# Layer 1's down product as three fp32r products, with the activations rounded and split in the same step

### Which function is being tuned?

```python
# layer 0: one expert per sequence
up, gate = x @ wu.T + bu, x @ wg.T + bg          # 128 -> 256
x = x + (silu(up) * gate) @ wd.T + bd            # 256 -> 128
# layer 1: the two best experts, weighed, and a shared MLP
for g, u, d, we in (expert1, expert2, shared):   # 128 -> 512 -> 128
    out += we * ((gelu(x @ g) * (x @ u)) @ d)
x = x + out
```

### What was edited?

The down product of layer 1 becomes three fp32r products per 128 hidden units. For that the down weights are rounded (ACT; DVE for the shared ones) and their remainders taken (POOL), and in each step gelu times up is written back over its up bank in PSUM, rounded there by ACT (`round_h`) and its remainder taken by DVE (`rest_h`). The up banks become three; the third is had by letting layer 0's down product use layer 0's up bank, for which `up0` waits for `x1_done`. The gelu and the product of a step, made one step ahead before, now stand in their own step, with the side work (layer 0's tanh, sigmoid, silu, product; weight rounding; residuals) between them and the rounding or the remainder. Layer 0's sigmoid, the copies of its biases and the remainder of x1 go from DVE to POOL, the rounding of x1 from DVE to ACT. The core of the diff:

```diff
-PS_RING = 2
+GATE_RING = 2
+UP_RING = 3
 LAG = 2
 AHEAD = 2
-assert STEPS % H_RING == 0 and STEPS % PS_RING == 0
-
-UP_AT, TANH_AT, SIGMOID_AT, SILU_AT, PRODUCT_AT, ROUND_AT, REST_AT, DOWN_AT = 1, 2, 2, 3, 4, 5, 5, 5
-
-RESIDUAL_AT, X_HI_AT, X_LO_AT = 0, 1, 2
-BIAS_AT = 1
+assert STEPS % H_RING == 0 and STEPS % GATE_RING == 0 and STEPS % UP_RING == 0
+
+UP_AT, TANH_AT, SIGMOID_AT, SILU_AT, PRODUCT_AT, ROUND_AT, REST_AT, DOWN_AT = 0, 3, 3, 4, 5, 5, 5, 5
+
+RESIDUAL_AT, X_HI_AT, X_LO_AT = 1, 4, 4
+BIAS_AT = 2
 
 W0_AT = {0: 0, 2: 1}
 
-W1_AT = {3: (1, 0, 1), 4: (2, 0, 1)}
+W1_AT = {0: (1, 1, 0), 2: (2, 1, 0), 3: (1, 0, 1), 5: (2, 0, 1)}
...
-        w1_hi = [sb(f"w1_hi{k}", [P, DOWN1], F32R) for k in range(MLPS)]
-        w1_lo = [sb(f"w1_lo{k}", [P, DOWN1], F32R) for k in range(MLPS)]
+        w1_hi = [sb(f"w1_hi{k}", [P, W1], F32R) for k in range(MLPS)]
+        w1_lo = [sb(f"w1_lo{k}", [P, W1], F32R) for k in range(MLPS)]
...
-        h = [sb(f"h1_{r}", [P, HALF * S]) for r in range(H_RING)]
+        h_end = sb("h1_end", [P, HALF * S])
+        h_hi = [sb(f"h1_hi{r}", [P, HALF * S], F32R) for r in range(H_RING)]
+        h_lo = [sb(f"h1_lo{r}", [P, HALF * S], F32R) for r in range(H_RING)]
...
-        gate1_ps = [ps(f"gate1_ps{r}") for r in range(PS_RING)]
-        up1_ps = [ps(f"up1_ps{r}") for r in range(PS_RING)]
+        gate1_ps = [ps(f"gate1_ps{r}") for r in range(GATE_RING)]
+        up1_ps = [ps(f"up1_ps{r}") for r in range(UP_RING)]
         out1_ps = ps("out1_ps")
-        up0_ps, gate0_ps, out0_ps = ps("up0_ps"), ps("gate0_ps"), ps("out0_ps")
+        up0_ps, gate0_ps = ps("up0_ps"), ps("gate0_ps")
+        out0_ps = up0_ps
...
+            return (gate1_ps[1], up1_ps[2]) if slot0(b) else (up0_ps, gate0_ps)
+
+        def h_at(s, parts):
+
+            return h_end if parts > 1 else up1_ps[s % UP_RING]
+
+        def h0_at(b):
+
+            return h0_first[b] if b < AHEAD else gate0_ps
...
                 nc.gpsimd.tensor_tensor(w1_lo[k][:, lo:hi], w1_raw[k][odd][:, lo:hi], w1_hi[k][:, lo:hi].bitcast(F32),
-                                        ALU.subtract).then_inc(w1_split[k], 1)
+                                        ALU.subtract).then_inc(w1_split[k][n], 1)
...
-            def layer1(b, odd, first=False, with0=True, last=False, last_x=False):
-
-                pieces = b * len(W1_AT) + len(W1_AT)
+            def copy_bias(b, odd):
+
+                pool.wait_ge(w0_loaded[odd], loaded(b, odd))
+                pool.wait_ge(x1_done, b)
+                nc.gpsimd.tensor_copy(bias0[0][:, :], w0_raw[odd][:, BIAS0:DOWN0]).then_inc(bias0_ready, 1)
+                nc.gpsimd.tensor_scalar(half_bup0[0][:, :], w0_raw[odd][:, BIAS0:BIAS0 + C0], 0.5, None,
+                                        ALU.mult).then_inc(bias0_ready, 1)
+
+            def sigmoid(b):
+
+                pool.wait_ge(tanh0_done, b - AHEAD + 1)
+                nc.gpsimd.tensor_scalar(sigmoid0[:, :], tanh0[:, :], 0.5, 0.5, ALU.mult, ALU.add
+                                        ).then_inc(sigmoid0_done, 1)
+
+            def rest_x1(b):
+                pool.wait_ge(x1_hi_done, b + 1)
+                nc.gpsimd.tensor_tensor(row(x1_lo, b), row(x1, b), row(x1_hi, b).bitcast(F32),
+                                        ALU.subtract).then_inc(x1_lo_done, 1)
+
+            def layer1(b, odd, first=False, with0=True, last=False, last_x=False, residual=True):
+
+                pieces = (b + 1) * len(W1_AT) - 1
                 for s in range(STEPS):
-                    if s in W1_AT and not last:
+                    if s == SIGMOID_AT and with0:
+                        sigmoid(b + AHEAD)
+                    if s in W1_AT and not (first and s == 0):
                         k, n, ahead = W1_AT[s]
-                        rest_w1(k, n, pieces + sorted(W1_AT).index(s) + 1, (odd + ahead) % 2)
+                        if not ahead or not last:
+                            rest_w1(k, n, pieces + sorted(W1_AT).index(s), (odd + ahead) % 2)
                     if s in W0_AT and with0 and not (first and s == 0):
                         rest_w0(W0_AT[s], b * 2 + AHEAD + W0_AT[s] + 1, odd)
+                    if s == BIAS_AT and with0:
+                        copy_bias(b + AHEAD, odd)
+                    if s == X_LO_AT and residual:
+                        rest_x1(b + 1)
...
+            rest_shared(2)
+            rest_w1(1, 1, 2, 0)
             rest_w0(0, AHEAD + 1, 0)
-            rest_w1(2, 0, 2, 0)
+            rest_w1(2, 0, 3, 0)
...
                 if not first:
-                    act.wait_ge(up1_ready, (b - 1) * STEPS + 2 * (k + 1))
+                    act.wait_ge((up1_ready, down_done)[n], (b - 1) * STEPS + 2 * (k + 1))
                 nc.scalar.copy(w1_hi[k][:, lo:hi], w1_raw[k][odd][:, lo:hi]).then_inc(w1_hi_done, 1)
...
-            def layer1(b, odd, first=False, with0=True, last=False, last_x=False):
+            def round_h(n, s, parts=1):
+
+                for i, cols in enumerate(split(parts)):
+                    act.wait_ge(h_done, n + 1 + i)
+                    nc.scalar.copy(h_hi[s % H_RING][:, cols], h_at(s, parts)[:, cols]).then_inc(h_hi_done, 1)
+
+            def round_x1(b):
+                act.wait_ge(x1_done, b + 1)
+                nc.scalar.copy(row(x1_hi, b), row(x1, b)).then_inc(x1_hi_done, 1)
+
+            def layer1(b, odd, first=False, with0=True, last=False, last_x=False, residual=True):
 
                 for s in range(STEPS):
-                    if last and s == STEPS - 2:
-                        gelu(b * STEPS + s + 1, s + 1, HALF)
-                    elif not last or s < STEPS - 1:
-                        gelu(b * STEPS + s + 1, (s + 1) % STEPS)
+                    parts = HALF if last and s == STEPS - 1 else 1
+                    gelu(b * STEPS + s, s, parts)
                     if first and s == 0:
                         round_w0(AHEAD, 0, 0)
-                    if s == ROUND_AT and with0:
-                        round_h0(b + AHEAD)
-                    if first and s == 1:
-                        round_w1(0, 0, 2, 0, first=True)
-                    elif s in W1_AT and not last:
+                    if s == TANH_AT and with0:
+                        half_tanh(b + AHEAD)
+                    if s in W1_AT and not (first and s == 0):
                         k, n, ahead = W1_AT[s]
-                        round_w1(b + ahead, (odd + ahead) % 2, k, n)
+                        if not ahead or not last:
+                            round_w1(b + ahead, (odd + ahead) % 2, k, n, first=first and not ahead)
                     if s in W0_AT and with0 and not (first and s == 0):
                         round_w0(b + AHEAD, odd, W0_AT[s])
-                    if s == TANH_AT and with0:
-                        half_tanh(b + AHEAD)
+                    if s == X_HI_AT and residual:
+                        round_x1(b + 1)
                     if first and 0 < s < STEPS - 1:
                         round_x(EARLY_X + s - 1)
                     if last_x and s == 0:
                         round_x(B - 1)
+                    round_h(b * STEPS + s, s, parts)
+                    if s == ROUND_AT and with0:
+                        round_h0(b + AHEAD)
 
...
-            gelu(0, 0)
             round_h0_first(1)
+            round_w1(0, 0, 1, 1, first=True)
+            round_w1(0, 0, 2, 0, first=True)
...
+            def round_shared(n):
+                lo, hi = SHARED_PIECES[n]
+                dve.wait_ge(shared_loaded[n], 16)
+                nc.vector.tensor_copy(w1_hi[0][:, lo:hi], w1_raw[0][0][:, lo:hi]).then_inc(shared_hi_done[n], 1)
...
-                    up = up1_ps[s % PS_RING][:, cols]
+                    up = up1_ps[s % UP_RING][:, cols]
                     if k:
-                        ins = nc.vector.scalar_tensor_tensor(h[r][:, cols], gelu_h[r][:, cols],
+                        ins = nc.vector.scalar_tensor_tensor(h_at(s, parts)[:, cols], gelu_h[r][:, cols],
                                                              mix[:, bass.ds(b * TOP_K + k - 1, 1)], up,
                                                              ALU.mult, ALU.mult)
                     else:
-                        ins = nc.vector.tensor_tensor(h[r][:, cols], gelu_h[r][:, cols], up, ALU.mult)
+                        ins = nc.vector.tensor_tensor(h_at(s, parts)[:, cols], gelu_h[r][:, cols], up, ALU.mult)
                     ins.then_inc(h_done, 1)
+
+            def rest_h(n, s, parts=1):
+                r = s % H_RING
+                for i, cols in enumerate(split(parts)):
+                    dve.wait_ge(h_hi_done, n + 1 + i)
+                    nc.vector.tensor_tensor(h_lo[r][:, cols], h_at(s, parts)[:, cols], h_hi[r][:, cols].bitcast(F32),
+                                            ALU.subtract).then_inc(h_lo_done, 1)
...
@@ -591,48 +651,37 @@
             def layer1(b, odd, first=False, residual=True, with0=True, last=False):
 
                 for s in range(STEPS):
```

(124 more changed lines are left out.)

1 line of the change is left out of this document (removed).

### What does the profiler show before the change?

The page is one execution under the profiler, slowest core; times in us unless marked ns, Lnnn a source line. Parts: engine busy times, 40 slices in busy tenths (PEclk is TensorE's granted clock), DMA queues, the critical chain, the costliest instruction groups (busy, mean ns, idle before and its releaser), DMA issues.

```text
span 144.8 us, 2587 instructions
## 1 busy us (share of the span) xinstructions
PE 135.1 (93%) x929; PEld 127.3 (88%) x929; DVE 85.8 (59%) x182; ACT 69.1 (48%) x119; POOL 59.0 (41%) x41
## 2 busy tenths in 40 slices
PE   5838769999999999999999999999999999999992
PEld 4537569999999999999999999999999999999991
DVE  1699887966944766358564674476535855325231
ACT  3276936478334761465426733466146521742310
POOL 0029423849912663249320960276524800570000
PEclk9987977999999999999999999999999999999999
DMA  1697798000553055602770087206520386001001
GB/s 64 203 238 270 262 395 365 32 0 0 217 192 142 2 187 165 229 3 27 247 298 13 0 253 229 102 0 205 169 103 0 42 231 233 5 0 36 0 0 36
DMA packets 5772, 18.82 MB, mean 130 GB/s; under 512 B 769, under 2 KB 2049, under 8 KB 5761
## 3 DMA queue, kind: packets, MB, share of 16 engines
q1 hardware_dynamic: 5616, 18.27, 37.5%
q10 hardware_dynamic: 144, 0.39, 0.7%
HBM read 17.62 MB, written 1.05 MB: 129 GB/s over the span
## 4 chain that ended last, share of the span: by engine, by line
PE 85%; DVE 7%; DMA 5%; issue 1%; SPq 0%
PE out_ps L753 29%; PE gate_ps L647 9%; PE gate_ps L651 9%; PE gate_ps L648 9%; PE up_ps L647 9%; PE up_ps L648 9%; PE up_ps L651 9%; DMA cond_sb<-cond 3%; DMA w_raw<-w 2%; DVE x_lo L569 2%; PE out_ps L651 2%; PE out_ps L648 1%; PE out_ps L647 1%; DVE w_hi L505 1%; DVE top_i L471 1%
## 5 line engine op out<-in xcount | busy, mean ns | idle before, releaser
L404 ACT ACTIVATE gelu_h<-gate_ps 128x512 f32<-128x512 f32 (+1 forms) x49 | 28.8, 589 | 53.4 <-PE gate_ps L651 53.2
L297 POOL TENSOR_TENSOR w_lo<-w_raw,w_hi 128x1024 fp32r<-128x1024 f32 x16 | 38.2, 2386 | 31.9 <-ACT w_hi L365 31.1
L753 PE MATMUL out_ps<-h,w_raw 128*128 128x256 f32 x192 | 48.9, 378 | 0.0
L580 DVE SCALAR_TENSOR_TENSOR h<-gelu_h,mix,up_ps 128x512 f32<-128x512 f32 (+1 forms) x33 | 24.0, 731 | 29.5 <-PE up_ps L651 28.0
L647 PE MATMUL gate_ps<-x_hi,w_hi 128*128 128x256 f32 x110 | 37.7, 343 | 0.5 <-DVE w_lo L507 0.5
L753 PEld LDWEIGHTS out_ps<-h,w_raw 128*128 128x128 f32 x192 | 32.8, 189 | 2.7
L647 PE MATMUL up_ps<-x_hi,w_hi 128*128 128x256 f32 x110 | 32.2, 293 | 0.0
L648 PE MATMUL gate_ps<-x_hi,w_lo 128*128 128x256 f32 x110 | 31.3, 284 | 0.0
L651 PE MATMUL gate_ps<-x_lo,w_hi 128*128 128x256 f32 x110 | 31.2, 284 | 0.0
L648 PE MATMUL up_ps<-x_hi,w_lo 128*128 128x256 f32 x110 | 31.0, 282 | 0.0
L651 PE MATMUL up_ps<-x_lo,w_hi 128*128 128x256 f32 x110 | 31.0, 282 | 0.0
(11 more groups left out here) (78 smaller groups left out, 124.0 us busy)
## 6 DMA issues: line engine op xcount, KB each, us to landing
w_raw<-w SPq DMA_DIRECT2D x16, 768.0 KB, 4.6
w_raw<-w SPq DMA_DIRECT2D x6, 386.5 KB, 4.4
out_t<-x SPq DMA_DIRECT2D x8, 128.0 KB, 4.5
w_raw<-shared SPq DMA_DIRECT2D x3, 256.0 KB, 4.8
x<-x_t SPq DMA_DIRECT2D x1, 640.0 KB, 7.0
w_raw<-w SPq DMA_DIRECT2D x2, 258.5 KB, 2.9
x<-x_t ACTq DMA_DIRECT2D x1, 384.0 KB, 4.4
w_raw<-w SPq DMA_DIRECT2D x2, 128.0 KB, 2.9
```

Source lines behind the costliest of these rows:

```text
L297: nc.gpsimd.tensor_tensor(w1_lo[k][:, lo:hi], w1_raw[k][odd][:, lo:hi], w1_hi[k][:, lo:hi].bitcast(F32), ALU.subtract).then_inc(w1_split[k ...
L404: nc.scalar.activation(gelu_h[s % H_RING][:, cols], gate1_ps[s % PS_RING][:, cols], ACT.Gelu_apprx_tanh).then_inc(gelu_done, 1)
L580: ins = nc.vector.scalar_tensor_tensor(h[r][:, cols], gelu_h[r][:, cols], mix[:, bass.ds(b * TOP_K + k - 1, 1)], up, ALU.mult, ALU.mult)
L753: last = nc.tensor.matmul(out1_ps[:, 0:S], raw[:, lo:lo + D], chunk(h[r], c), start=s == 0 and c == 0, stop=s == STEPS - 1 and c == HALF - 1)
```

### How fast was the old version?

| what | before |
|---|---|
| median of 3 runs | 145.49 us (145.35 to 145.57) |
| the profiled execution's own time | 146.6 us |
| its span in the trace | 144.8 us |
| PE busy | 135.1 us, 93% |
| DVE busy | 85.8 us, 59% |
| ACT busy | 69.1 us, 48% |
| POOL busy | 59.0 us, 41% |
| PE's share of the chain that ended last | 85%, of it 29% in the down product of layer 1 |

### Did it help?

New time over old: 1.0243, so slower.

The changed kernel takes 148.99 us (median of 8 runs, 148.83 to 149.45), the kernel before 145.49 us (145.35 to 145.89): ratio 1.0243, 95% interval 1.0229 to 1.0257. It is slower by 3.5 us.

What follows compares the result with a forecast made beforehand. The prediction took TensorE to bound the kernel in layer 1's steps: 145.5 us less 8.4 saved, plus 2.3 (0.8 behind the last step, 1.5 for first sequence and stalls), gave 139.4 us, 8 in 10 between 136.8 and 143.2 us.

Steps and rivals of the forecast that it cites:

- 1.5 us for the first sequence and single stalls: In the first sequence, with more rounding ahead of the first gelu, and for single stalls: 1.5 us added to the time.
- more rounding ahead of the first gelu: A stall in the first sequence, counted within the 1.5 us added there, with no size of its own.
- The saving of 8.4 us in 48 steps: Layer 1's down product: 0.69 us as six fp32r products, 0.865 us before; saves 0.175 us a step, 8.4 us in all.
- The loop of product, rounding and remainder: Between ACT and DVE in layer 1's steps: about 2.1 us a loop, as long as TensorE's step.
- The tail: Behind the last step: 0.8 us added for the rounding and remainder there.
- The prediction's own way to a slower kernel: In some layer 1 steps side work and loop don't overlap, about 2.5 us each; ends at 147 us; slower 0.11.

### Why the prediction missed

The forecast was 139.4 us, 6.1 us faster; measured were 148.99 us, 3.5 us slower. It was a sum of three terms, and one of them decided the sign.

**The main cause.** In the first sequence the changed kernel loses 8.25 us, counted at the first gate product of its fifth step of layer 1 (29.97 us before, 38.22 us after), up to which both kernels have made the same products. Before the change the three small operations of the routing weights on DVE stood behind the second product of gelu and up, when the first down product had its input. The change no longer makes the product one step ahead, so they now stand between the first product and its new remainder, and TensorE waits for that remainder. GpSimd works in one piece from 21.1 to 28.2 us (remainders of down weights, which the change gave it, and behind them one of 2.35 us for gate and up weights, which before began only after the routing weights), and beside it the three operations on 16 numbers per partition last 3.65 us; before they took 1.18 us, and 0.17 us each with GpSimd idle. TensorE waits 3.5 us, then 1.3 us more for x1, the output of layer 0, and between 27.6 and 37.8 us its granted clock is at half. With the routing weights moved to a gap of DVE alone, the kernel took 144.14 us (ratio to before 0.9924, 0.9895 to 0.9954); with GpSimd's long operation held back alone and DVE's order unchanged, 146.57 us; with the residual that makes x1 one step earlier alone, 146.95 us. With the clock kept up by products of zeros in the waits alone it took 147.59 us. These parts aren't independent: a shorter wait also leaves less half clock, so they don't add up.

**The block.** The `tensor_scalar` on 128x16 began 0.11 us behind GpSimd's operation of 2.35 us, took 2.27 us and ended 0.03 us after it; it took 0.17 us when GpSimd was idle. The remainder of the step, with one input in PSUM and one in SBUF, took 0.69 us in all sequences beside a GpSimd that was busy 62% of the span. In "SBUF — State Buffer", section "Who interferes with whom", the Trainium skill says that VectorE and GpSimd share a pair of SBUF ports, that VectorE contends for it in a 2-port mode (which `tensor_scalar` can enter) or, with a GpSimd that reads SBUF, when it has two SBUF inputs, that whoever issues first then holds the pair for its whole instruction while the other blocks, and that VectorE with at most one SBUF input outside those modes doesn't contend. The trace agrees with both halves, in the 2.27 us and in the 0.69 us; which mode the `tensor_scalar` ran in isn't to be seen in it.

**The step that failed: 1.5 us for the first sequence and single stalls, where 8.25 us were lost.** The prediction didn't lay out DVE's order in step 0 of the first sequence, where the diff puts the remainder behind the routing weights, and it gave DVE's operations the durations of the product from 40 us on, 0.75 us. There were two hints in the kernel before: at its start a remainder of 128x256 from two SBUF inputs took 2.51 us, from 16.78 us on, against 0.6 us in the middle; and from 40 us on layer 0's remainder of 128x512 from two SBUF inputs took 1.20 us on average. The stall that the prediction did name, more rounding ahead of the first gelu, was there: TensorE waited 0.7 us for the gelu. It doesn't show at the third step's gate (23.34 us before, 23.20 us after), as the kernel before ran at half clock just ahead of it, from 19.8 to 23.2 us, and the changed one at full; that is luck. Beside GpSimd's work the remainder of layer 0's h, next ahead on DVE, took longer too (two operations, 2.51 us, 0.76 us before), and the first product started at 23.98 us, 0.9 us after its gelu was done.

**The saving of 8.4 us in 48 steps: right in kind, mis-sized.** The prediction took 0.175 us off each step for the cheaper down product. A step in the last sequence is 2.08 us, 2.07 were forecast. But over the 44 steps from that gate product on to the last up product 5.07 us came back, where 44 x 0.175 = 7.7 us were counted. About 1.8 us of the difference are spacings of over 0.2 us between products, 13 of them and nearly all where the next sequence waits for the x1 remainder from GpSimd; the other 0.8 us were not taken apart; the remaining products start 0.116 us apart on average, not 0.115 us.

**The loop of product, rounding and remainder: right in size, and not the cause.** It was given 2.1 us, as long as a step of TensorE, from rows of 0.60 and 0.75 us; the operations took 0.75, 0.59 and 0.69 us, 2.03 us in all. Behind the first sequence TensorE's waits name no remainder of h. The run with the routing weights and the first residual both moved earlier, with this loop untouched, took 142.93 us (ratio 0.9857, 0.9796 to 0.9917). That shows that the loop isn't the cause of the loss; whether it costs a little isn't shown.

**The tail: 0.8 us were added for rounding and remainder behind the last step, 0.3 us came off.** From the start of the last up product to the end it is 5.59 us before and 5.31 us after.

**The prediction's own way to a slower kernel** (side work that doesn't overlap with the loop, 147 us) came near the measured time by another road: the loss is in one sequence, not in every step.

**What stays open.** The run with the routing weights and the residual moved ended 3.5 us above the forecast. Its trace shows a wait of 1.4 us for GpSimd at the end of the first sequence, 0.3 us in the changed kernel; how far another order on GpSimd would go wasn't tried.

### What carries over to other kernels?

When a change puts a new operation behind others on an engine, read that engine's order in the first pass by itself: one-off work that was free there may now stand ahead of what TensorE waits for, and durations of other operations from the steady part needn't hold there. Before giving GpSimd more work or moving its work, look for small operations of VectorE on SBUF operands that stand on the path; make them while GpSimd is idle, or keep GpSimd back for a moment. A wait of TensorE of some microseconds should be priced with the slow products that may follow it, and what is won at one wait should be checked against the next engine in line.

### What did the runs show of the hardware?

A DVE operation on 128x16 numbers took 2.27 us beside a 2.35 us operation of GpSimd, and 0.17 us without it: its size alone doesn't give its time.

After a standstill of 3.5 us the granted clock of TensorE was at half for longer than the standstill: it fell at 27.6 us and was full again at 37.8 us, although the engine worked without a gap from 32.0 us on. "TensorE: Matmul & The Clock Gate" of the Trainium skill, section "What's actually happening", has the throttled rate as the default that activity releases; the trace agrees, at 0.50 after the idle time and at 1.00 with zeros multiplied in its place. In the kernel before the clock was at 0.50 from 20 to 22 us as well, at the same point of the work where the changed kernel ran at 1.00, so single stretches at the start differ from kernel to kernel. They differ between executions of one kernel too: with the routing weights moved, the mean granted clock was 0.976 in six executions (143.48 to 144.15 us) and 0.964 in four (144.84 to 145.30 us).
